# Eight shared-expert blocks of a cross-attention and mixture-of-experts layer move from their own pass into the attention iterations

## The chip, the cores and the metric

The kernel runs on one NeuronCore of a Trainium2 chip. The metric is the device time of one execution in microseconds, the median over several runs. Its engines work on instruction queues of their own: TensorE (PE, matmul and transpose into PSUM), VectorE (DVE), ScalarE (ACT), GpSimd (POOL) and SyncE (SP, which issues most DMAs). They meet through semaphores only. PSUM has eight banks of 512 fp32 values in each of 128 partitions.

## The reference

```
x: (8, 256, 512), ctx: (8, 256, 512)
x = x + xattn(layernorm(x))        # Q = xn Wq^T; scores = coef * Q ctx^T; keep the 54 largest of
                                   # each row; softmax; att ctx; Wo^T
x = x + ffn(layernorm(x))
ffn: 16 experts of inner size 352, top 6 of the softmax of x gate_w^T, weights normalised;
     y = sum_e c_e * (silu(x w1_e^T) * (x w3_e^T)) w2_e^T
     + a shared expert of inner size 704 = two halves of 352
```

All is fp32. The kernel works with pairs: each operand is a high part (fp32r) and the rest, a low part, and each product is three matmuls (high by high, high by low, low by high).

## The kernel before

The 2048 tokens are 16 tiles of 128, two to a batch. There are three parts.

**Attention.** For i from -2 to 8, `iteration(i)` of each engine holds steps of several batches: queries of batch i+2, scores of i+1, the choice of the 54 largest of batch i (`first_round`, `top_round`, `masked_probs`, VectorE), attention and output projection of i-1 (`attend`, `project`), then the second layer norm of i-1, and the router of i-2 (transposes of the normalized tokens, `logits`, softmax, top 6, `ranks`) and positions and scatter of i-3. Every result in PSUM is taken by ScalarE as the high part (`hi`, line 807) and by VectorE as the low part (`lo`, line 991). GpSimd splits the context (`split_ctx_t`, `split_ctx_n`), takes inverse roots for the layer norms (`root1`, `root2`) and issues the scatters: twelve indirect DMAs per batch, which write the normalized tokens to their experts' rows of `sorted_dram`. The normalized tokens lie in a ring of three buffers, the third of which (`xn2_last`) is in `arena`, under `ys`, `hid` and `silu` of the blocks.

**Blocks.** A block is one tile of tokens through one set of weights: transpose (`block_transpose`, line 646), `gate_up` (24 matmuls of 352 columns, line 656), Silu on ScalarE (line 870) and the product (`hidden`, line 1256) on VectorE, `hidden_transpose` (line 666), `down` (9 matmuls of 512 columns, line 677), and the taking of y. Blocks 0 to 15 are the first half of the shared expert (set 0, all 16 tiles), read back from `xn2_dram`; then come the routed blocks, expert by expert (108 in this run), and 16 for the second half of the shared expert, with the gathers that add up the routed rows. The weights of set 0 come in two parts: ScalarE and VectorE split them before iteration 5 and in iteration 8 (`first_hi_half`, `first_lo_half`). Set 1 is split in four pieces among the first blocks (`next_hi_piece`, `next_lo_piece`), and every later set by GpSimd (`split_into`, lines 1580 and 1582), after a load into `raw`.

**Between them**, here the bridge: the blocks 0 to 15, and beside them the router of the last batch, the tables of the routed blocks (`table_rows`, `tables_ready`, `rows_y`) and, on SyncE, in this order: the loads of blocks 4 to 15, each behind the transpose of the block four before, then (with `pads_ready`) 19 stores of zeros behind each expert's rows and two into `y_dram` (lines 498 to 503), the load of set 2, which waits for the last piece of set 1, and the first loads of sorted tokens (line 513).

The order on each engine is the order in which the code issues; each engine waits in it.

## Time and profile before

| | |
|---|---|
| median of 3 runs | 1285.72 us (1279.93 to 1287.42) |
| profiled execution | 1285.01 us, span 1283.1 us |
| TensorE matmul busy | 1153.5 us (90%) |
| VectorE busy | 615.2 us (48%) |
| GpSimd busy | 525.4 us (41%) |
| ScalarE busy | 302.4 us (24%) |
| mean granted TensorE clock | 0.951 |

The span is from the first to the last instruction of the profiled execution. Busy time leaves out waiting. The granted clock is the share of 2.4 GHz that TensorE was given; its two levels are 1.2 and 2.4 GHz.

### The profile page before, as it was taken

What the parts mean: (1) busy time and instruction counts of PE and PEld (TensorE: products, weight loads), DVE (VectorE), ACT (ScalarE), POOL (GpSimd) and SP (SyncE); (2) the same over time, 40 slices, a digit from 0 to 9 for tenths busy, and PEclk for the clock granted to TensorE, in tenths of its full rate; (3) what the DMA queues carried; (4) which work ended last, traced back from release to release, by engine and by line L of the source; (5) the groups of instructions that cost most, each with busy time, mean ns of one, the idle gap of its engine ahead of it and who ended that gap; (6) DMA issues with size and microseconds to landing.
All of it is one profiled execution on the core that took longest, in us unless ns stands there. A gap on an engine that the chain in (4) does not pass through costs nothing.

```text
span 1283.1 us, 24043 instructions
## 1 busy us (share of the span) xinstructions
PE 1153.5 (90%) x6894; PEld 1069.5 (83%) x6895; DVE 615.2 (48%) x1430; ACT 302.4 (24%) x562; POOL 525.4 (41%) x381
## 2 busy tenths in 40 slices
PE   4799887666997999999999999999999999998883
PEld 4788776556997999999999999999999999996772
DVE  4788888627332333333333333333333333357775
ACT  3333432232211222222122222222222222221110
POOL 3445765555004444144404404414444040037775
PEclk9889887868998999999999999999999999999996
DMA  6123535454166443344244234423442422247776
GB/s 247 50 101 115 197 141 199 175 212 165 33 225 224 163 149 98 130 144 141 82 149 149 78 137 148 149 82 141 147 143 82 149 74 79 77 134 247 245 239 192
DMA packets 74601, 187.09 MB, mean 146 GB/s; under 512 B 10448, under 2 KB 10448, under 8 KB 72000
## 3 DMA queue, kind: packets, MB, share of 16 engines
q1 hardware_dynamic: 53680, 103.80, 23.7%
q0 software_dynamic: 20880, 82.79, 18.8%
q8 instruction: 20, 0.33, 0.1%
q14 instruction: 21, 0.17, 0.0%
HBM read 115.51 MB, written 71.04 MB: 145 GB/s over the span
## 4 chain that ended last, share of the span: by engine, by line
PE 68%; issue 5%; POOL 5%; DVE 4%; DMA 4%; SPq 2%; ACT 1%; POOLq 0%; DVEq 0%; ACTq 0%
PE ps L656 36%; PE ps L677 19%; PE ps L646 4%; PE ps L666 3%; PE ps L619 3%; POOL raw L1642 2%; PE ps L608 1%; DMA tab<-y_dram,idx_now 1%; POOL x L1642 1%; DMA x<-y_dram,idx_now 1%; POOL sorted_dram L1520 1%; DMA sorted_dram<-tab 1%; DVE tail L991 1%; DVE acc L1279 1%; PE ps L569 1%
## 5 line engine op out<-in xcount | busy, mean ns | idle before, releaser
L656 PE MATMUL ps<-slots,tail 128*128 (+1 forms) x3360 | 580.4, 328 | 0.0
L656 PEld LDWEIGHTS ps<-slots,tail 128*128 128x128 f32 x3360 | 543.8, 191 | 0.0
L677 PE MATMUL ps<-slots,tail 128*128 (+1 forms) x1260 | 314.4, 394 | 10.5 <-DVE tail L991 10.2
L677 PEld LDWEIGHTS ps<-slots,tail 128*128 128x128 f32 x1260 | 233.6, 189 | 52.8 <-issue 6.9
L1580 POOL CAST slots<-raw 128x4352 fp32r<-128x4352 f32 x16 | 61.1, 3821 | 466.9 <-PE ps L677 376.5
L1256 DVE TENSOR_TENSOR arena<-arena,ps 128x352 f32<-128x352 f32 x140 | 72.7, 519 | 358.2 <-ACT arena L870 358.1
L807 ACT ACTIVATE tail<-ps 128x512 fp32r<-128x512 f32 (+2 forms) x296 | 151.3, 557 | 349.5 <-PE ps L646 320.0
L991 DVE TENSOR_TENSOR tail<-ps,tail 128x512 fp32r<-128x512 f32 (+2 forms) x296 | 178.3, 638 | 57.1 <-ACT tail L807 57.1
L870 ACT ACTIVATE arena<-ps 128x352 f32<-128x352 f32 x140 | 65.2, 466 | 458.7 <-PE ps L656 448.8
L1582 POOL TENSOR_TENSOR slots<-raw,slots 128x4352 fp32r<-128x4352 f32 x16 | 153.2, 9574 | 1.4
L1267 DVE COPY arena<-ps 128x512 f32<-128x512 f32 x108 | 74.7, 692 | 120.6 <-PE ps L677 120.6
L646 PEld LDWEIGHTS ps<-ident,arena 128*128 128x128 f32 x560 | 70.7, 144 | 44.6 <-DMA arena<-xn_dram 18.7
L646 PE MATMUL ps<-ident,arena 128*128 128x128 f32 x560 | 87.2, 278 | 22.7 <-DMA arena<-xn_dram 14.5
L1520 POOL DMA_INDIRECT sorted_dram<-xn_all,idx_now x72 | 76.5, 1062 | 24.4 <-issue 18.9
L666 PE MATMUL ps<-ident,arena 128*128 128x128 f32 x420 | 70.4, 278 | 12.1 <-DVE arena L1256 11.9
L1642 POOL DMA_INDIRECT raw<-y_dram,idx_now x64 | 65.6, 1026 | 23.9 <-issue 13.7
L619 PE MATMUL ps<-slots,tail 128*128 128x512 f32 x192 | 56.2, 458 | 10.3 <-DVE tail L991 10.3
L666 PEld LDWEIGHTS ps<-ident,arena 128*128 128x128 f32 x420 | 51.1, 143 | 13.6 <-DVE arena L1256 11.3
L619 PEld LDWEIGHTS ps<-slots,tail 128*128 128x128 f32 x192 | 42.9, 227 | 21.3 <-DVE tail L991 8.7
L1279 DVE SCALAR_TENSOR_TENSOR acc<-raw,wgt,acc 128x512 f32<-128x512 f32 (+1 forms) x64 | 47.5, 749 | 20.0 <-DMA raw<-y_dram,idx_now 18.3
L589 PE MATMUL ps<-slots 128*128 128x256 f32 x384 | 48.9, 288 | 6.4 <-DVE slots L991 6.4
L589 PEld LDWEIGHTS ps<-slots 128*128 128x128 f32 x384 | 48.3, 197 | 7.4 <-issue 5.7
(159 smaller groups left out, 746.3 us busy)
## 6 DMA issues: line engine op xcount, KB each, us to landing
arena<-sorted_dram SPq DMA_DIRECT2D x108, 256.0 KB, 2.6
y_dram<-arena SPq DMA_DIRECT2D x108, 256.0 KB, 2.1
raw<-w POOLq DMA_DIRECT2D x14, 1408.0 KB, 7.0
arena<-xn_dram SPq DMA_DIRECT2D x32, 256.0 KB, 3.7
raw<-w POOLq DMA_DIRECT2D x28, 256.0 KB, 7.5
sorted_dram<-tab SPq DMA_DIRECT2D x19, 256.0 KB, 2.0
acc<-x SPq DMA_DIRECT2D x8, 512.0 KB, 9.3
raw<-ctx_t SPq DMA_DIRECT2D x8, 512.0 KB, 3.3
```

The lines of the kernel that those rows point to most:

```text
L589: mm = pe.matmul(ps_qo[:, j, :], w, a, start=n == 0, stop=n == len(prods) - 1)
L619: mm = pe.matmul(ps_y[t], o, w, start=n == 0, stop=n == len(prods) - 1)
L646: mm = pe.transpose(ps_bx[:, c, :], xb[j][:, c * P:(c + 1) * P], ident[:, :])
L656: mm = pe.matmul(bank, a[:, c, :], slots[:, bass.ds(off + at, INNER)], start=c == 0 and part == 0 and w == 0, stop=c == KC - 1 and part == 1)
L666: mm = pe.transpose(ps_ht[:, c, :], hid[:, c * P:(c + 1) * P], ident[:, :])
L677: mm = pe.matmul(ps_y[j % 2], a[:, c, :], slots[:, bass.ds(off + at, D)], start=c == 0 and part == 0 and w == 0, stop=c == HC - 1 and part ...
L807: act.activation(dst, src, ACT.Copy).then_inc(done, 1)
L991: dve.tensor_tensor(dst, src, f32(high), ALU.subtract).then_inc(done, 1)
L1267: dve.tensor_copy(ys[j % 2], ps_y[j % 2]).then_inc(y_taken, 1)
L1520: pool.indirect_dma_start(sorted_dram[:, :], bass.IndirectOffsetOnAxis(idx_now[0][:, t, k:k + 1], 0), xn2[b % XN2S][:, t, :], None).then_i ...
L1582: pool.tensor_tensor(slots[:, at + WSET:at + SLOT], raw[:, :], f32(slots[:, at:at + WSET]), ALU.subtract)\
L1642: pool.indirect_dma_start(ring[i % RING], None, y_dram[:, :], bass.IndirectOffsetOnAxis(idx_now[j // 2][:, j % 2, k:k + 1], 0))\
```

## The change

`INSIDE` is 4: the shared blocks of set 0 for batches 0 to 3, eight tiles, run in iterations 2 to 5 on the transposed tokens that the router needs anyway, split by `shared_tokens_hi` and `shared_tokens_lo`. Eight blocks (`FIRST`) of set 0 stay in the bridge, for batches 4 to 7, written out with `bridge(n)`. Every block number of the tables goes down by eight.

PSUM is laid out anew. Banks 4 and 5 hold queries and attention, then gate and up of the blocks; banks 6 and 7 gate and up of the inside blocks, then block and hidden transposes. Banks 0 to 3 are passed on one by one among probabilities, both tiles of x, the router's tokens, logits, hidden, ranks, scores, both tiles of the projection and both results of the inside blocks, so that taking x, queries and the router's tokens is cut in halves or tiles, each with a count of its own.

The order within an iteration is new on every engine. Set 0 is loaded and split before iteration 1, its low part by GpSimd. `positions` moves from the start of VectorE's iteration to behind the logits, and on GpSimd `scatter(i-3, 0)` stands ahead of `root1(i+3)` as before, but `split_ctx_n` and `root2` ahead of both. `hid` and `silu` lie ahead of `ys` in `arena`. `ln1_apply(i+3)` ends ScalarE's iteration. Smaller edits: Wq is split in two halves, one VectorE product by a broadcast is two by a scalar, `weighed`, `cmp_e` and `shifts` use memory that exists.

Of PSUM and of each `iteration` the new lines are shown, kept ones without a sign; lines that went are left out there.

```diff
--- before.py
+++ after.py
+INSIDE = 4
+FIRST = TILES - INSIDE * TPB
-BLOCKS = TILES + ROUTED + TILES
+BLOCKS = FIRST + ROUTED + TILES
...
+        hid, at = carve(arena, at, HPAD)
+        silu, at = carve(arena, at, INNER)
         ys = [None] * 2
         for j in range(2):
             ys[j], at = carve(arena, at, D)
-        hid, at = carve(arena, at, HPAD)
-        silu, at = carve(arena, at, INNER)
...
+        tokens_in_bank = [ps[:, r, :].rearrange("p (c n) -> p c n", n=P) for r in range(4)]
+        ps_pt = ps[:, 0, :].rearrange("p (c n) -> p c n", n=SEQ)
+        ps_xt = [tokens_in_bank[0], tokens_in_bank[1]]
+        ps_x2 = [tokens_in_bank[1], tokens_in_bank[1]]
+        ps_lg = ps[:, 2, 0:TPB * EXPERTS].rearrange("p (t e) -> p t e", e=EXPERTS)
+        ps_sht = tokens_in_bank[2][:, 0:HC, :]
...
+        ps_sc = ps[:, 3, :].rearrange("p (t n) -> p t n", n=SEQ)
+        ps_proj = [ps[:, 3, :], ps[:, 0, :]]
+        ps_sy = [ps[:, 3, :], ps[:, 2, :]]
+        ps_qo = ps[:, 4:6, :].rearrange("p a (b n) -> p (a b) n", n=SEQ)
+        ps_sg = ps[:, 6, 0:INNER]
+        ps_su = ps[:, 7, 0:INNER]
+        ps_y = [ps[:, 0, :], ps[:, 3, :]]
+        ps_g = ps[:, 4, 0:INNER]
+        ps_u = ps[:, 5, 0:INNER]
+        ps_bx = ps[:, 6, :].rearrange("p (c n) -> p c n", n=P)
+        ps_ht = ps[:, 7, 0:HPAD].rearrange("p (c n) -> p c n", n=P)
...
+            iteration(-2)
+            sp.wait_ge(wo_split, 1)
             sp.dma_start(stage[:, 0:HALF_A], sw13_v[:, 0, 0:HALF_A]).then_inc(set0_in[0], 16)
+            iteration(-1)
             sp.wait_ge(first_lo, 1)
             sp.wait_ge(pads_zeroed, 1)
             sp.dma_start(stage[:, 0:W13 - HALF_A], sw13_v[:, 0, HALF_A:W13]).then_inc(set0_in[1], 16)
             load_down(stage[:, W13 - HALF_A:WSET - HALF_A], sw2_v, 0, set0_in[1])
-            iteration(BATCH - 1)
+            for i in range(0, BATCH):
+                iteration(i)
...
             def scores(b):
...
+                    reached(pe, x1_ready, 2 * (b - 2) + 1)
...
+            def transpose_x2(b, t):
+                reached(pe, xn2_ready, b * 2 + t + 1)
+                reached(pe, xt_lo, 2 * min(b + 3, BATCH - 1) + 2)
+                if b or t:
+                    reached(pe, x2_taken, 2 * b + t)
+                if b or t:
+                    reached(pe, sx_lo, min(2 * b + t, 2 * INSIDE))
+                for c in range(KC):
+                    mm = pe.transpose(ps_x2[t][:, c, :], xn2[b % XN2S][:, t, c * P:(c + 1) * P], ident[:, :])
                 mm.then_inc(x2_mm, 1)
...
+            def shared_gate_up(b, t):
+                s = 2 * b + t
+                reached(pe, sx_lo, s + 1)
+                if s == 0:
+                    reached(pe, first_lo, 2)
+                else:
+                    reached(pe, shid_ready, s)
...
+                mm.then_inc(sgu_mm, 1)
+
+            def shared_hidden(b, t):
+                s = 2 * b + t
+                reached(pe, shid_ready, s + 1)
+                reached(pe, sy_added, 2 * b)
...
+                mm.then_inc(sht_mm, 1)
+
+            def shared_down(b, t):
+                s = 2 * b + t
+                reached(pe, sht_lo_ready, s + 1)
+                if t == 0:
+                    reached(pe, sc_taken, min(b + 4, BATCH))
+                    reached(pe, x1_ready, 2 * (b + 1) + 1)
...
+                mm.then_inc(sdown_mm, 1)
...
             def iteration(i):
                 if within(i - 1):
                     transpose_probs(i - 1)
+                if within(i - 2):
+                    transpose_x2(i - 2, 0)
+                if inside(i - 3):
+                    shared_down(i - 3, 1)
+                if within(i - 1):
+                    attend(i - 1)
+                if inside(i - 2):
+                    shared_gate_up(i - 2, 0)
+                if i == BATCH:
+                    block_transpose(0, 0)
+                if within(i - 1):
+                    project(i - 1)
+                if within(i - 2):
+                    transpose_x2(i - 2, 1)
+                if inside(i - 2):
+                    shared_hidden(i - 2, 0)
+                if within(i + 1):
+                    scores(i + 1)
                 if within(i + 2):
                     transpose_x(i + 2)
+                if within(i - 3):
+                    ranks(i - 3)
                 if within(i - 2):
                     logits(i - 2)
+                if inside(i - 2):
+                    shared_gate_up(i - 2, 1)
+                    shared_down(i - 2, 0)
                 if within(i + 2):
+                    queries(i + 2, 0)
+                if inside(i - 2):
+                    shared_hidden(i - 2, 1)
+                if within(i + 2):
+                    queries(i + 2, 1)
...
+            def bridge(n):
+                block_transpose(n + 1, (n + 1) % UNROLL)
+                hidden_transpose(n - 1)
+                gate_up(n, n % UNROLL, 0)
+                down(n - 1, (n - 1) % UNROLL, 0)
+
             gate_up(0, 0, 0)
             block_transpose(1, 1)
-            transpose_x2(BATCH - 1)
+            transpose_x2(BATCH - 1, 0)
             hidden_transpose(0)
-            logits(BATCH - 1)
+            transpose_x2(BATCH - 1, 1)
             block_transpose(2, 2)
             gate_up(1, 1, 0)
+            ranks(BATCH - 2)
+            logits(BATCH - 1)
             down(0, 0, 0)
+            bridge(2)
             ranks(BATCH - 1)
+            bridge(3)
+            bridge(4)
             table_rows()
-            group(0, start=2, static=0)
-            with pe.Fori(1, TILES // UNROLL) as g:
-                group(g, static=0)
+            for n in range(5, FIRST):
+                bridge(n)
...
             def iteration(i):
                 if within(i - 1):
+                    reached(act, pt_mm, i)
+                    reached(act, o_mm, i - 1)
                     hi(pt[0], ps_pt, pt_hi)
+                if inside(i - 2):
+                    shared_tokens_hi(i - 2, 0)
                 if within(i - 2):
+                    take_x2(i - 2, 0)
                 if within(i):
                     exponent(i, 0)
                     exponent(i, 1)
+                if within(i - 1):
+                    reached(act, o_mm, i)
+                    reached(act, y_mm, 2 * (i - 1))
+                    hi(ot[0], ps_qo, o_hi)
+                if inside(i - 2):
+                    shared_silu(i - 2, 0)
+                if i == BATCH:
+                    tokens_hi(0, 0)
+                if inside(i - 2):
+                    shared_tokens_hi(i - 2, 1)
+                if within(i - 2):
+                    take_x2(i - 2, 1)
+                if inside(i - 2):
+                    shared_hidden_hi(i - 2, 0)
                 if within(i + 1):
                     take_scores(i + 1)
+                if within(i + 2):
+                    tokens_in_hi(i + 2)
+                if i == -2:
+                    hi_of_wo_and_coef()
                 if within(i - 1):
+                    ln2_apply(i - 1)
                 if within(i - 2):
                     router_exp(i - 2)
+                if inside(i - 2):
+                    shared_silu(i - 2, 1)
+                if within(i + 2):
+                    queries_hi(i + 2, 0)
+                if inside(i - 2):
+                    shared_hidden_hi(i - 2, 1)
+                if within(i + 2):
+                    queries_hi(i + 2, 1)
                 if within(i + 3):
                     ln1_apply(i + 3)
...
+            iteration(-2)
+            iteration(-1)
             first_hi_half(0)
+            iteration(0)
             first_hi_half(1)
...
             def iteration(i):
+                if within(i + 1):
+                    queries_lo(i + 1, 1)
+                if i == -1:
+                    ln1_stats(i + 3)
+                if within(i - 1):
+                    lo(pt[1], ps_pt, pt[0], pt_hi, i, pt_lo)
+                if within(i):
+                    dve.wait_ge(sc_taken, i + 1)
+                    first_round(i)
+                if inside(i - 2):
+                    shared_tokens_lo(i - 2, 0)
+                if inside(i - 3):
+                    shared_add(i - 3, 1)
+                if within(i):
+                    top_round(i, 1)
+                    top_round(i, 2)
+                if within(i - 1):
+                    lo(ot[1], ps_qo, ot[0], o_hi, i, o_lo)
+                if within(i):
+                    top_round(i, 3)
+                if inside(i - 2):
+                    shared_hid(i - 2, 0)
+                if i == BATCH:
+                    tokens_lo(0, 0)
+                if within(i):
+                    top_round(i, 4)
+                if within(i - 1):
+                    residual(i - 1)
+                if inside(i - 2):
+                    shared_tokens_lo(i - 2, 1)
+                    shared_hidden_lo(i - 2, 0)
+                if within(i - 1):
+                    norm_stats(i - 1, stats2, mv2, ve2, negm2, ln2_var)
+                if within(i):
+                    top_max(i, 5, 0)
+                    top_max(i, 5, 1)
+                    top_replace(0)
+                    top_replace(1)
+                if within(i + 2):
+                    tokens_in_lo(i + 2)
...
+                if within(i + 3) and i >= 0:
                     ln1_stats(i + 3)
                 if within(i - 3):
                     positions(i - 3, 0)
                     positions(i - 3, 1)
                 if within(i - 2):
                     router_max(i - 2)
                 if within(i):
                     top_max(i, 6, 0)
                     top_max(i, 6, 1)
+                if within(i - 3):
+                    positions(i - 3, 2)
                 if within(i):
                     masked_probs(i)
+                if within(i - 3):
+                    positions(i - 3, 3)
                 if within(i):
                     sum_inverse(i)
                 if within(i - 2):
+                    router_softmax(i - 2, 0)
+                if inside(i - 2):
+                    shared_hid(i - 2, 1)
+                if within(i - 2):
+                    router_softmax(i - 2, 1)
+                    router_softmax(i - 2, 2)
+                if inside(i - 2):
+                    shared_add(i - 2, 0)
+                if within(i - 2):
+                    router_top(i - 2, 0)
+                    router_top(i - 2, 1)
+                    router_top(i - 2, 2)
+                    router_weights(i - 2, 0)
                     router_weights(i - 2, 1)
+                if within(i + 2):
+                    queries_lo(i + 2, 0)
+                if inside(i - 2):
+                    shared_hidden_lo(i - 2, 1)
                 if within(i - 2):
                     router_weights(i - 2, 2)
...
+            add_tile(0, 0, INSIDE * TPB)
+            front(2, 2)
+            add_tile(1, 1, INSIDE * TPB + 1)
...
+            def first_lo_half(half):
+                pool.wait_ge(first_hi, half + 1)
+                src, high, low = split_piece(0, half)
+                step.alone()
+                pool.tensor_tensor(low, src, f32(high), ALU.subtract).then_inc(first_lo, 1)
+                if half == 0:
+                    pool.wait_ge(first_lo, 1)
+                    pool.memset(stage[rest:P, WSET - HALF_A - D:WSET - HALF_A], 0.0).then_inc(pads_zeroed, 1)
+                    pool.wait_ge(pads_zeroed, 1)
+
             def iteration(i):
+                if i == -1:
                     root1(i + 3)
                 if within(i):
                     split_ctx_n(i)
                 if within(i - 1):
                     root2(i - 1)
+                if within(i + 2):
+                    split_ctx_t(i + 2)
+                if i == -2:
+                    root1(i + 3)
+                if within(i - 3):
+                    scatter(i - 3, 0)
+                if within(i + 3) and i >= 0:
+                    root1(i + 3)
                 if within(i - 3):
                     scatter(i - 3, 1)
...
+            iteration(-2)
+            iteration(-1)
+            first_lo_half(0)
+            iteration(0)
+            first_lo_half(1)
+            for i in range(1, BATCH):
```

TensorE in iteration 3 before, from the transposes of the probabilities to the queries of batch 5 (`arena` holds probabilities and x, `xn_all` normalized tokens, `slots` weights, x, queries and context, `tail` probabilities and attended rows):

```order
L598 MATMUL ps<-ident,arena 128x128 x4
L578 MATMUL ps<-ident,arena 128x128 x8
L627 MATMUL ps<-ident,xn_all 128x128 x8
L569 MATMUL ps<-slots 128x256 x24
L608 MATMUL ps<-tail,slots 128x256 x24
L634 MATMUL ps<-raw_gw,x 128x16 x8
L619 MATMUL ps<-slots,tail 128x512 x24
L589 MATMUL ps<-slots 128x256 x48
```

and the same iteration with the change, to the scores of batch 4:

```order
L640 MATMUL ps<-ident,arena 128x128 x4
L679 MATMUL ps<-ident,xn_all 128x128 x4
L733 MATMUL ps<-slots,sht 128x512 x9
L652 MATMUL ps<-tail,slots 128x256 x24
L707 MATMUL ps<-slots 128x352 x24
L668 MATMUL ps<-slots,tail 128x512 x24
L679 MATMUL ps<-ident,xn_all 128x128 x4
L720 MATMUL ps<-ident,raw 128x128 x3
L600 MATMUL ps<-slots 128x256 x24
```

The scores (L569, now L600) stood between the transposes and `attend`; now `shared_down` (L733) does, and `shared_gate_up` (L707) stands between `attend` and `project`.

GpSimd in iteration 3 before, from `split_ctx_t(5)` to `split_ctx_n(3)` (`rstd` and `shift` are the outputs of `root1` and `root2`):

```order
L1483 CAST slots<-raw 128x1024
L1485 TENSOR_TENSOR slots<-raw,slots 128x1024
L1516 COPY idx_now<-idx 128x12
L1520 DMA sorted_dram<-xn_all,idx_now 35328x512 x6
L1498 TENSOR_TENSOR rstd<-ve,neghalf 128x2
L1500 TENSOR_TENSOR shift<-negm,rstd 128x2
L1492 CAST slots<-raw 128x1024
L1494 TENSOR_TENSOR slots<-raw,slots 128x1024
```

and with the change, from `split_ctx_n(3)` to `root1(6)`:

```order
L1671 CAST slots<-raw 128x1024
L1673 TENSOR_TENSOR slots<-raw,slots 128x1024
L1677 TENSOR_TENSOR rstd<-ve,neghalf 128x2
L1679 TENSOR_TENSOR shift<-negm,rstd 128x2
L1663 CAST slots<-raw 128x1024
L1665 TENSOR_TENSOR slots<-raw,slots 128x1024
L1695 COPY idx_now<-idx 128x12
L1699 DMA sorted_dram<-xn_all,idx_now 35328x512 x6
L1677 TENSOR_TENSOR rstd<-ve,neghalf 128x2
L1679 TENSOR_TENSOR shift<-negm,rstd 128x2
```

The first six DMAs of a scatter stand ahead of `root1` in both; what moved is the work ahead of them, and on VectorE the row numbers (`idx`) that they wait for.

## Rows read from the trace of the kernel before

**Rows 1.** Windows by stage: us, each engine's busy time (instructions), clock, DMA.
```profile
78.20:186.22 108.02, 94.94 (x647) 87.32 (x645) 94.51 (x347) 41.35 (x64) 66.58 (x65) 0.91 0.35 127
186.22:255.40 69.18, 48.41 (x276) 41.97 (x274) 51.92 (x203) 20.77 (x33) 41.26 (x44) 0.81 0.54 199
255.40:399.17 143.77, 112.95 (x629) 104.31 (x627) 55.79 (x132) 30.82 (x55) 37.86 (x39) 0.87 0.50 178
399.17:1283.10 883.93, 845.58 (x5008) 787.00 (x5008) 362.28 (x597) 181.47 (x375) 349.88 (x196) 0.98 0.42 138
```
**Rows 2.** Timeline of TensorE, iteration 3: start, us, group, [idle before <- releaser].
```profile
104.11 1.04 PE L627 MATMUL ps<-ident,xn_all 128*128 128x128 f32 x8
105.34 3.11 PE L569 MATMUL ps<-slots 128*128 128x256 f32 x24 [0.19 <-DVE posbase L1130]
108.40 3.13 PE L608 MATMUL ps<-tail,slots 128*128 128x256 f32 x24
111.37 1.86 PE L634 MATMUL ps<-raw_gw,x 128*128 128x16 f32 x16
115.50 7.34 PE L619 MATMUL ps<-slots,tail 128*128 128x512 f32 x24 [2.28 <-DVE tail L991]
122.68 5.91 PE L589 MATMUL ps<-slots 128*128 128x256 f32 x48
```
**Rows 3.** Timeline of TensorE, iteration 5: scores after a wait, and project.
```profile
162.36 5.43 PE L569 MATMUL ps<-slots 128*128 128x256 f32 x24 [4.25 <-DVE posbase L1130]
...
173.05 5.73 PE L619 MATMUL ps<-slots,tail 128*128 128x512 f32 x24 [0.68 <-DVE tail L991]
```
**Rows 4.** Timeline of TensorE, one steady block of the bridge.
```profile
351.75 4.09 PE L656 MATMUL ps<-slots,tail 128*128 128x352 f32 x24
355.67 2.22 PE L677 MATMUL ps<-slots,tail 128*128 128x512 f32 x9
...
358.42 1.85 PE L656 MATMUL ps<-slots,tail 128*128 128x352 f32 x10
```
**Rows 5.** Timeline of TensorE, the first block and the waits of the bridge.
```profile
255.40 6.08 PE L656 MATMUL ps<-slots,tail 128*128 128x352 f32 x24
...
273.84 0.90 PE L666 MATMUL ps<-ident,arena 128*128 128x128 f32 x3 [11.04 <-DVE arena L1256]
...
320.16 4.20 PE L677 MATMUL ps<-slots,tail 128*128 128x512 f32 x9 [5.48 <-DVE tail L991]
...
399.17 1.12 PE L646 MATMUL ps<-ident,arena 128*128 128x128 f32 x4 [7.95 <-DMA arena<-sorted_dram]
```
**Rows 6.** The page's groups: line, engine, op | busy, mean ns | idle before.
```profile
L1256 DVE TENSOR_TENSOR arena<-arena,ps 128x352 f32<-128x352 f32 x140 | 72.7, 519 | 358.2 <-ACT arena L870 358.1
L807 ACT ACTIVATE tail<-ps 128x512 fp32r<-128x512 f32 (+2 forms) x296 | 151.3, 557 | 349.5 <-PE ps L646 320.0
L991 DVE TENSOR_TENSOR tail<-ps,tail 128x512 fp32r<-128x512 f32 (+2 forms) x296 | 178.3, 638 | 57.1 <-ACT tail L807 57.1
```
**Rows 7.** Timeline of GpSimd: a scatter's start, the root behind it; a set's subtraction.
```profile
112.04 0.20 POOL L1516 COPY idx_now<-idx 128x12 int32<-128x12 int32 x1
...
121.58 0.20 POOL L1500 TENSOR_TENSOR shift<-negm,rstd 128x2 f32<-128x2 f32 x1
...
402.54 9.58 POOL L1582 TENSOR_TENSOR slots<-raw,slots 128x4352 fp32r<-128x4352 f32 x1
```
**Rows 8.** Timeline of ScalarE: a layer norm's application, and a table load.
```profile
100.79 1.52 ACT L826 ACTIVATE xn_all<-acc,shift,rstd 128x512 f32<-128x512 f32 x2 [6.81 <-POOL shift L1500]
...
279.18 0.60 ACT L807 ACTIVATE tail<-ps 128x512 fp32r<-128x512 f32 x1 [0.27 <-PE ps L646]
279.80 1.28 ACT L870 ACT_TABLE_LOAD   x1
```
**Rows 9.** Timeline of SyncE's queue: the first pads, the first sorted loads.
```profile
360.22 16.74 SPq L498 DMA_DIRECT2D sorted_dram<-tab  x16
...
393.70 1.49 SPq L513 DMA_DIRECT2D arena<-sorted_dram  x2
```

578 lines of the change are left out of this document (278 added, 300 removed).

## The prediction

> **What bounds the kernel now.** I read the windows by stage first, then TensorE's timeline inside one iteration, then its waits between attention and the routed blocks, then SyncE's queue. The windows [rows 1] show three stages. From 78.20 to 255.40 run the attention iterations 2 to 8, from 255.40 (the start of the first shared block) to 399.17 the bridge, the first 16 blocks, and from 399.17 to the end 883.93 us of blocks that the change does not touch. In that last stage TensorE runs at a granted clock of 0.98 and is the bound. In iterations 2 to 5 (78.20 to 186.22, 108.02 us) TensorE is busy 94.94 us and VectorE 94.51 us: neither waits long for the other, and only 13 us of TensorE's time are free. In iterations 6 to 8 TensorE is busy 48.41 of 69.18 us; VectorE's top-k chain bounds. In the bridge TensorE is busy 112.95 of 143.77 us, and its idle 31 us are mostly single waits [rows 5]: 11.04 us for `hidden(0)`, 5.48 us for a split behind VectorE's row arithmetic, 7.95 us for the first sorted tokens. One steady block takes 358.42 - 351.75 = 6.67 us [rows 4].
>
> So the eight shared blocks that move into iterations 2 to 5 cannot hide as a whole: their own TensorE work is four times what is free there. The gain has to come from the bridge.
>
> **Iterations 2 to 5.** Full-clock prices are from iteration 3, start to start or the duration less 0.17 us of overlap with the next group [rows 2]: eight transposes of x2 0.9, of x the same and four of probabilities half of it, scores 3.05, attend 2.95, logits 1.7, queries 5.75; project 5.6 (5.73 less the overlap, [rows 3]; the 7.34 of [rows 2] is a slow-clock instance). Added per tile: gate_up 355.67 - 351.75 = 3.92, down 2.06, hidden transpose 0.3 [rows 4]; the transposes of x2 are only split. Ranks add 0.1. A full new iteration is 33.9 us of TensorE work, iteration 2 31.8 (no second down, no ranks). VectorE had 94.51 / 4 = 23.6 us per iteration; it gains two splits of tokens, two of hidden, two products and two adds, 5 us at the page's 0.5 to 0.7 us each [rows 6], so about 28.5: TensorE is now the bound.
>
> Hand-offs that it no longer covers. At the start of an iteration `attend` needs the split of the probabilities. ScalarE takes queries (0.6), `ln1_apply` (1.5) and the probabilities (0.6) in turn, then VectorE splits (0.7) [rows 6, 8]: 3.5 us after the last query, with 2.9 us of cover (0.9 in iteration 2). That is 0.6 us, 2.6 in iteration 2. `project` waits some 0.5 us each time for the split of the attended rows, since VectorE does its first three top-k rounds before it.
>
> One wait is new. GpSimd issues `scatter(i-3, 0)` ahead of `root1(i+3)`, as before, but the row numbers for it now come late in the iteration, since `positions` waits for the logits: I put them at 29.2 us. From the copy of the numbers to the shift is 121.78 - 112.04 = 9.7 us [rows 7], so `ln1_apply` ends at 40.5 and the split at 41.8, where iteration 3 is over at about 34.5. `attend` starts 7.3 us into the next one, covered for 2.9: 4.4 us idle instead of 0.6, after iterations 3 and 4. Behind ScalarE's waiting `ln1_apply` stand the copy of the probabilities and all of VectorE's next iteration.
>
> Clock: after a wait of 4.25 us the clock in the profile is down and scores take 5.43 instead of 3.1; after 2.28 us project takes 7.34, after 0.68 us 5.73 [rows 2, 3]. I charge 2.3 us for each 4.4 us wait, 1.5 for the 2.6 us one and 0.5 in iteration 3: 6.6 us.
>
> The four come to 34.9 + 35.0 + 38.8 + 38.8 + 6.6 = **154.1 us** for 108.0, **+46.1**. Bounds: no waits at all 133.5; 176 if every iteration takes 44, as with a third of the work at the low clock of [rows 3]. I am near the low end because the waits I can name are short.
>
> ScalarE alternates Exp and Silu four times an iteration, so sixteen table loads are new. In the trace one takes 1.28 us, starts 0.02 us after the copy ahead of it and lies before the wait of its Silu [rows 8], so it delays nothing: ScalarE goes from 10.3 to 20 us of 34.5. The Trainium skill ("ScalarE: Activation LUTs", section "What ACT_TABLE_LOAD costs") says a switch costs about 2.66 us, as a drain comes with the load. By it the copy of the attended rows would be some 1.4 us late in four iterations and the sum about 5 us higher; the row shows no such drain, and I go by the row.
>
> **Start and iteration 1.** The weights of the shared set are now split early: ScalarE's two copies (2 us each by their size) and GpSimd's two subtractions, 9.58 us for 4352 columns [rows 7], so 4.7 and 4.9 for 2112 and 2240. GpSimd's first stands ahead of `split_ctx_n(0)`, `split_ctx_t(2)` and `root1(3)`, so `ln1_apply(3)` ends near 55, then ScalarE copies the second half before the probabilities of batch 0. `attend(0)` starts near 58, about as before, but VectorE's top-k of batch 1 now stands behind it, and nothing covers the splits. I take iteration 2 to start at 82 instead of 78.2: **+3.8** (bounds 0, as Wq in halves saves 4 us at the very start, and +8).
>
> **Iterations 6 to 8.** Same top-k chain; the order of waits differs by fractions: 70.5 for 69.2, **+1.3** (bounds -3 and +6).
>
> **The bridge.** Eight blocks fewer is 8 x 6.67 = 53.4 us. The 11.04 us wait goes: `hid` and `silu` no longer lie over the third buffer of normalized tokens, so no scatter is waited for; `ys` lies there now and is first used in the routed part. With the wait goes the low clock behind it (the block at 255.40 took 6.08 us for 4.09). What is late next is SyncE. It pads the sorted buffer: from 360.22 to the first sorted load at 393.70, 33.5 us with the load of set 2 between, and 5.5 more until TensorE starts at 399.17 [rows 5, 9]. Before, it got to that only at 360 because the loads of blocks 4 to 15 stood ahead; now these are 4 to 7, and `pads_ready` decides, after the last ranks and `positions`. From the new start of `gate_up(0)`: two blocks with routing between 16.5, `bridge(2)` to 23.6, positions and `pad_tab` to 27, pads to 51. The load of set 2 also needs the fourth piece of set 1, behind VectorE's 7 us of row arithmetic and `front(6)`, at about 57; 5 us of issue, 1.3 to the first sorted load, 5.5 to TensorE: **69 us** after the start of the bridge for 143.8, **-74.8**. TensorE is through with block 6 by then, so some 10 us of waiting stay at the first sorted transpose. Bounds: 58 if only its own work counted, 80 with one more wait such as the 5.48.
>
> **Behind it** nothing changes: the same blocks in other banks; set 2 is split long before its first block. 0, give or take 2.
>
> **The sum.** 1285.0 for the profiled execution (span 1283.1 and 1.9 around it) + 3.8 + 46.1 + 1.3 - 74.8 = 1261.4. The median of the runs shown is 0.7 above that execution, so **1262 us**, 1.8% faster.
>
> **The rivals.**
> *Smooth hand-offs.* The row numbers come earlier than I put them, or the probabilities' split finds cover; iterations 2 to 5 take 34.3 each at full clock: 137, so 1245. For it: queries and shared matmuls stand back to back. Against: the order on GpSimd, and the waits of VectorE for `project` tiles already now.
> *The clock falls at every hand-off (slower).* Four banks are passed on among a dozen uses, and each pass is a wait of TensorE for ScalarE and VectorE. At the low clock scores cost 1.75 times as much [rows 2, 3]. If a third of the work in iterations 2 to 5 ran so, each would take 34 x 0.75 / 3 = 8.5 us more, 44 with the waits: 176 for 108, and 1284 in all; with half of the work 12.7 more, 191 and 1299. It decides from a third on, which is nearly half of the time at the low level, a mean granted clock under 0.77; the same iterations now have 0.91 and iterations 6 to 8 0.81 [rows 1]. Against: TensorE has nearly always work queued.
> The Trainium skill ("TensorE: Matmul & The Clock Gate", section "A second HAM failure mode: psum-queue depth-cycling") describes just this, small idles at each bank change that make the clock fall and rise. The clock of 0.91 with waits of 0.2 to 4.3 us agrees in part.
> *The bridge keeps its length.* The gain there is only the eight blocks and the 11 us, as SyncE's padding, the scatters on GpSimd (three batches of 16 us after `root2(7)`) or the row arithmetic end 10 us later: 79 instead of 69, 1272.
>
> **How the numbers follow.** Forecast 0.62, smooth 0.14, longer bridge 0.10, falling clock 0.14. A measurement of this kernel tells 0.5% (6.4 us) from no change, so faster means below 1279.3. The forecast, the smooth case and the longer bridge lie below it but for 0.03; of the clock's 0.14, 0.02 lies below, 0.05 within and 0.07 above. Faster 0.85, same 0.08, slower 0.07. The range takes most of the smooth case and the longer bridge, and half of the way to the falling clock: 1242 to 1279.
>
> **What would show it.** Right: the start of `gate_up(0)` near 305 and of the first sorted transpose near 374; `attend` waiting 4 us for the probabilities' split in iterations 4 and 5 and ScalarE's `ln1_apply` for GpSimd's shift ahead of it; no wait for a scatter at the first hidden product; a wait of about 10 us at the first sorted transpose; sixteen table loads of 1.28 us more. Wrong: iterations 2 to 5 over 165 or under 142 us, a granted clock there below 0.85, or a bridge over 80 us. A routed stage other than 884 us would upset the assumption that the banks do not matter.

## The result, and the profile after

The changed kernel takes **1272.66 us** (median of 6 runs, 1271.66 to 1275.19); the kernel before took 1284.97 us beside it. The ratio is **0.9914, interval 0.9892 to 0.9936**: 0.9% faster, where 1.8% was forecast. The profiled execution has a span of 1270.3 us.

| stage, us | before | forecast | after |
|---|---|---|---|
| start of iteration 2 | 78.2 | 82.0 | 87.6 |
| iterations 2 to 5 | 108.0 | 154.1 | 147.6 |
| iterations 6 to 8 | 69.2 | 70.5 | 72.4 |
| bridge | 143.8 | 69.0 | 79.3 |
| behind it | 883.9 | 883.9 | 883.5 |

The windows by stage that answer to [rows 1] (columns as there):

```profile
87.57:235.18 147.61, 137.38 (x920) 129.22 (x919) 110.06 (x388) 72.33 (x115) 61.48 (x61) 0.97 0.27 93
235.18:307.53 72.35, 53.27 (x282) 46.48 (x281) 46.37 (x179) 18.52 (x32) 41.01 (x45) 0.76 0.46 170
307.53:386.80 79.27, 52.88 (x311) 47.51 (x310) 40.67 (x128) 20.96 (x35) 41.91 (x42) 0.83 0.86 309
386.80:1270.30 883.50, 845.41 (x5008) 787.12 (x5008) 362.71 (x597) 181.23 (x375) 350.02 (x196) 0.98 0.41 138
```

Iterations 2 to 5 run at a granted clock of 0.97 and came in below the forecast. The bridge shows what went wrong: its DMA share is 0.86 at 309 GB/s, where [rows 1] had 0.50 and 178. TensorE's timeline, with attend(0) and queries(2), the two announced waits of attend, and the end of the bridge:

```profile
46.83 8.59 PE L630 MATMUL ps<-slots 128*128 128x256 f32 x48 [6.02 <-DVE slots L1152]
60.67 5.49 PE L652 MATMUL ps<-tail,slots 128*128 128x256 f32 x24 [4.82 <-DVE tail L1152]
...
162.99 5.49 PE L652 MATMUL ps<-tail,slots 128*128 128x256 f32 x24 [3.87 <-DVE tail L1152]
...
203.00 4.58 PE L652 MATMUL ps<-tail,slots 128*128 128x256 f32 x24 [3.60 <-DVE tail L1152]
...
361.78 4.21 PE L783 MATMUL ps<-slots,tail 128*128 128x512 f32 x9 [4.79 <-DVE tail L1152]
...
386.80 1.11 PE L748 MATMUL ps<-ident,arena 128*128 128x128 f32 x4 [20.81 <-DMA arena<-sorted_dram]
```

The 11.04 us wait of [rows 5] is gone, but the first sorted transpose waits 20.81 us, not 10. SyncE's queue up to it (it answers to [rows 9]), and its waits in the same stretch:

```profile
334.92 20.51 SPq L530 DMA_DIRECT2D sorted_dram<-tab  x16
355.47 1.21 SPq L532 DMA_DIRECT2D y_dram<-tab  x2
356.88 7.77 SPq L535 DMA_DIRECT2D sorted_dram<-tab  x3
364.70 2.18 SPq L537 DMA_DIRECT2D raw<-w  x1
366.92 4.94 SPq L491 DMA_DIRECT2D raw<-w  x3
380.07 3.70 SPq L545 DMA_DIRECT2D arena<-sorted_dram  x4
```
```profile
SPq L555 <- DMA sorted_dram<-xn_all,idx_now: 5.0, 1, 5.0
...
SPq L555 <- DMA sorted_dram<-tab: 2.3, 1, 2.3
```

Sixteen pads take 20.51 us to issue where [rows 9] had 16.74, and from the end of set 2's issue (371.9) to the first sorted load 8.2 us pass, 7.3 of them in the two waits above: first for the pads to land, then for the last scatter, which GpSimd issued at 369.57. The windows of 10 us through the bridge (the last two numbers are DMA share and GB/s) say why:

```profile
317.00:327.00 10.00, 10.00 (x71) 9.45 (x70) 5.55 (x30) 4.45 (x7) 6.75 (x8) 1.00 0.79 291
327.00:337.00 10.00, 9.65 (x61) 8.53 (x60) 7.30 (x21) 2.83 (x5) 5.15 (x6) 1.00 0.38 144
337.00:347.00 10.00, 10.00 (x64) 8.87 (x63) 7.84 (x29) 3.33 (x7) 7.93 (x7) 1.00 0.93 345
347.00:357.00 10.00, 9.99 (x61) 9.28 (x59) 6.72 (x9) 2.62 (x5) 4.67 (x5) 1.00 0.82 304
357.00:367.00 10.00, 4.21 (x9) 2.81 (x9) 6.93 (x10) 1.46 (x2) 7.89 (x7) 0.66 1.03 373
367.00:377.00 10.00, 0.00 (x0) 0.00 (x0) 0.00 (x0) 0.00 (x0) 2.89 (x3) 0.66 1.02 370
377.00:387.00 10.00, 0.20 (x1) 0.21 (x2) 0.00 (x0) 0.00 (x0) 0.62 (x1) 0.50 1.01 338
```

From 337 on the DMA engines are nearly full (share 0.82 to 0.93), from 357 on full. Zero pads (19 of 256 KB), 4 MB of zeros for spare result rows, set 2 (2.2 MB), the scatters of batches 6 and 7 and the sorted loads now share 50 us. Before, 25.6 MB were spread over 144 us, and the last scatter went out at 313.14, 47 us ahead of the first pad.

### The profile page after: what moved, and what is told of

It reads as the page before. It is cut to its first block, busy times and chain, and to the rows that moved or that the text cites. A ratio compares the mean times of both kernels' runs of the same rounds, so it can differ in the third digit from the quotient of the medians.

```text
span 1270.3 us, 24034 instructions
## 1 busy us (share of the span) xinstructions
PE 1144.5 (90%) x6862; PEld 1062.5 (84%) x6863; DVE 613.8 (48%) x1453; ACT 324.4 (26%) x603; POOL 534.4 (42%) x384
## 4 chain that ended last, share of the span: by engine, by line
PE 65%; DMA 5%; issue 4%; POOL 4%; DVE 3%; SPq 2%; ACT 0%; POOLq 0%; DVEq 0%; ACTq 0%
PE ps L760 34%; PE ps L783 18%; PE ps L748 4%; PE ps L770 3%; POOL raw L1836 2%; PE ps L668 2%; DMA tab<-y_dram,idx_now 1%; DMA x<-y_dram,idx_now 1%; DMA sorted_dram<-tab 1%; PE ps L652 1%; POOL x L1836 1%; DVE acc L1471 1%; SPq L529 1%; DMA raw<-y_dram,idx_now 1%; PE ps L707 1%
## 5 line engine op out<-in xcount | busy, mean ns | idle before, releaser
L760 PE MATMUL ps<-slots,tail 128*128 (+1 forms) x3168 | 544.5, 327 | 0.0
L760 PEld LDWEIGHTS ps<-slots,tail 128*128 128x128 f32 x3168 | 510.0, 190 | 0.0
L783 PE MATMUL ps<-slots,tail 128*128 (+1 forms) x1188 | 297.5, 395 | 10.7 <-DVE tail L1152 10.7
L783 PEld LDWEIGHTS ps<-slots,tail 128*128 128x128 f32 x1188 | 221.2, 190 | 50.4 <-DVE tail L1152 10.4
L934 ACT ACTIVATE tail<-ps 128x512 fp32r<-128x512 f32 (+2 forms) x280 | 142.9, 559 | 333.1 <-PE ps L748 306.1
L1448 DVE TENSOR_TENSOR arena<-arena,ps 128x352 f32<-128x352 f32 x132 | 68.7, 521 | 329.3 <-ACT arena L1024 329.3
L1152 DVE TENSOR_TENSOR tail<-ps,tail 128x512 fp32r<-128x512 f32 (+2 forms) x280 | 168.9, 638 | 83.6 <-ACT tail L934 83.5
L748 PE MATMUL ps<-ident,arena 128*128 128x128 f32 x528 | 80.7, 276 | 34.8 <-DMA arena<-sorted_dram 20.8
L748 PEld LDWEIGHTS ps<-ident,arena 128*128 128x128 f32 x528 | 65.0, 142 | 55.8 <-DMA arena<-sorted_dram 21.5
L770 PE MATMUL ps<-ident,arena 128*128 128x128 f32 x396 | 65.6, 275 | 1.8 <-DVE arena L1448 1.8
L630 PE MATMUL ps<-slots 128*128 128x256 f32 x384 | 53.4, 302 | 12.4 <-DVE slots L1152 12.4
L668 PE MATMUL ps<-slots,tail 128*128 128x512 f32 x192 | 52.1, 433 | 9.0 <-DVE tail L1152 6.6
L668 PEld LDWEIGHTS ps<-slots,tail 128*128 128x128 f32 x192 | 40.1, 211 | 19.1 <-DVE tail L1152 7.4
L652 PE MATMUL ps<-tail,slots 128*128 128x256 f32 x192 | 35.5, 362 | 19.1 <-DVE tail L1152 19.1
```

Of the source, the lines that this page charges most:

```text
L630: mm = pe.matmul(ps_qo[:, j, :], w, a, start=n == 0, stop=n == len(prods) - 1)
L668: mm = pe.matmul(ps_proj[t], o, w, start=n == 0, stop=n == len(prods) - 1)
L748: mm = pe.transpose(ps_bx[:, c, :], xb[j][:, c * P:(c + 1) * P], ident[:, :])
L760: mm = pe.matmul(bank, a[:, c, :], slots[:, bass.ds(off + at, INNER)], start=c == 0 and part == 0 and w == 0, stop=c == KC - 1 and part == 1)
L770: mm = pe.transpose(ps_ht[:, c, :], hid[:, c * P:(c + 1) * P], ident[:, :])
L783: mm = pe.matmul(ps_y[j % 2], a[:, c, :], slots[:, bass.ds(off + at, D)], start=c == 0 and part == 0 and w == 0, stop=c == HC - 1 and part ...
```

## The experiments

**Theory:** the bridge ends when its bytes are moved. **Rivals:** GpSimd's order of the scatters, SyncE's time to issue, and, for the whole, that the moved blocks never paid. Positions below are starts in TensorE's timeline; "wait" is that at the first sorted transpose.

| kernel | ratio to before | attend(1) | down(5) | first sorted | wait |
|---|---|---|---|---|---|
| after | 0.9914 | 91.0 | 361.8 | 386.8 | 20.8 |
| e1_ypads | 0.9874 | 90.9 | 362.8 | 379.5 | 12.5 |
| e2_set2 | 0.9897 | 92.5 | 364.4 | 384.5 | 15.9 |
| e3_scatter_free | 0.9917 | 92.8 | 364.9 | 385.0 | 15.9 |
| e4_root_first | 0.9846 | 92.6 | 354.4 | 380.4 | 21.8 |
| e5_combo | 0.9695 | 92.2 | 350.5 | 356.5 | 2.1 |
| e6_start | 0.9922 | 88.9 | 360.5 | 385.6 | 20.8 |
| e9_combo_start_rows | 0.9762 | 89.0 | 345.3 | 354.9 | 7.3 |
| e13_start_rows6 | 0.9673 | 87.3 | 345.4 | 354.0 | 6.4 |
| e14_rows6 | 0.9687 | 92.6 | 347.4 | 356.8 | 7.0 |

The intervals reach 0.0022 to 0.0030 to each side, some 3 us. The same code at the start gives attend(1) at 90.7 to 92.8, so single profiles are compared by stretches.

**Bytes out of the way: e1_ypads.** In SyncE's iteration:
```
...
+                if 1 <= i <= BATCH:
+                    h = i - 1
+                    sp.dma_start(y_v[:, ROUTED - EXPERTS + 2 * h:ROUTED - EXPERTS + 2 * h + 2, :],
+                                 zeros.unsqueeze(1).broadcast_to([P, 2, D])).then_inc(padded, 16)
...
-            for half in range(2):
-                sp.dma_start(y_v[:, ROUTED - EXPERTS + half * 8:ROUTED - EXPERTS + half * 8 + 8, :],
...
```


> Change: the 4 MB of zeros for the spare rows of the routed results leave SyncE's queue behind the sorted pads and go out in eight parts of 512 KB, one in each of iterations 1 to 8. Theory (the bridge now ends when its bytes are moved: from 337 to 387 us the DMA engines are 0.8 to 1.0 busy at 300 to 370 GB/s): 4.19 MB at 0.35 MB/us are 12 us; the first sorted transpose comes 9 to 12 us earlier than 386.8, its wait falls from 20.8 to about 10, total 1259 to 1263; the iterations stay within 1 us, as DMA is not full there. Rival A (the last scatters, issued by GpSimd until 370.5, bound by GpSimd's own order): their issue does not move, first sorted load lands at 381 at the earliest, gain 0 to 3 us, 1270 to 1273. Rival B (issue time of SyncE's queue): two issues of 1.2 us go, gain 2.4 us, 1270.

From down(5) to the first sorted transpose it is 16.7 us for 25.0: 8.3 less, near the theory's 9 to 12, well over rivals A and B. The median fell by 0.4%, about 5 us, to 1266.81, less than the 1259 to 1263 expected; 4 us more stand behind the bridge in this profile (887.7 for 883.5). Why, this run does not show: the clock of that stage is 0.98 in both.

**e2_set2.** The four lines that load set 2 go behind the first `load_sorted` group.

> Change: SyncE issues the load of set 2 behind the first four sorted loads instead of ahead of them. Theory (bytes): 1.4 MB and three quarter MB, 2.2 MB in all at 0.35 MB/us, leave the time before the first sorted load: 4 to 6 us less, 1266 to 1269, and the first sorted load lands in 3 us instead of 6.7. Rival A (GpSimd's issue of the scatters bounds): the first sorted load starts at 378 to 380 as now, gain only from its shorter landing, 2 to 3 us, 1270. Rival B (SyncE's 7.1 us of issue for set 2): first sorted load 7 us earlier only if nothing else was waited for, but the trace of the kernel after shows 7.3 us of waits for landings behind this issue, so gain 0. The split of set 2 on GpSimd ends later (about 405 to 410) and must stay ahead of its first block; if not, a new wait on TensorE for it shows and eats the gain.

The stretch is 20.1 us, 4.9 less, the size that the theory had; the median is 0.2% lower, inside the interval. But the first sorted load starts only 0.9 us earlier after down(5) (17.4 us for 18.3), as rival A had it, and 4.1 us come from its landing, 2.6 us for 6.7, which both had. So this run alone does not part the theory from rival A. The first sorted loads in SyncE's queue:

```profile
381.84 3.71 SPq L542 DMA_DIRECT2D arena<-sorted_dram  x4
```

**e3_scatter_free.**
```
-                    if within(b - 1):
-                        pool.wait_ge(scattered[(b - 1) % XN2S], ((b - 1) // XN2S + 1) * (16 * TPB * TOPK))
-                    step.did(pool.tensor_copy(idx_now[0][:, :, :], idx[:, 2 * b:2 * b + 2, :]))
+                    if within(b - 2):
+                        pool.wait_ge(scattered[(b - 2) % XN2S], ((b - 2) // XN2S + 1) * (16 * TPB * TOPK))
+                    step.did(pool.tensor_copy(idx_now[b % 2][:, :, :], idx[:, 2 * b:2 * b + 2, :]))
```


> Change: GpSimd copies the row numbers of batches alternately into two buffers, so a batch's scatters wait for those of two batches before, not one. Theory (bytes): the two waits of 3.9 us on GpSimd before the scatters of batches 6 and 7 go, but the same bytes move, so the first sorted load starts at most 1 to 2 us earlier, 1271 to 1273. Rival A (GpSimd's issue order bounds the bridge): last scatter issued 4 us earlier for the wait before batch 7 (up to 8 for both), first sorted transpose 4 to 8 us earlier, 1265 to 1269.

Neither side is clean. The stretch fell by 5.0 us, which I had given to rival A. Batch 7's scatters start at 344.78 instead of 351.73 although down(5) is 3.1 us later, so 10 us earlier in the bridge, of which half reached its end. Two of its windows tell why:

```profile
327.00:337.00 10.00, 10.00 (x68) 9.36 (x67) 7.52 (x34) 3.71 (x6) 7.39 (x9) 1.00 0.63 229
...
367.00:377.00 10.00, 2.12 (x5) 1.11 (x4) 0.69 (x1) 0.00 (x0) 0.00 (x0) 0.67 1.03 371
```

The half empty 327 to 337 moved 229 GB/s for 144, 0.85 MB more or 2.4 us at 350 GB/s, and GpSimd was through while the engines stayed full to the end. That accounts for half of the 5.0 us. The theory needs this addition: bytes can also be moved forward into a hole. SyncE no longer waits for a scatter here, only 3.0 us for the pads, so GpSimd's order (rival A) has a part in the bridge's end, which this run does not separate from the bytes. The median shows no gain (0.9917), so that the 5 us reach the total is not shown by this kernel alone.

**The order on GpSimd: e4_root_first.**
```
-                if within(i - 3):
-                    scatter(i - 3, 0)
                 if within(i + 3) and i >= 0:
                     root1(i + 3)
                 if within(i - 3):
+                    scatter(i - 3, 0)
                     scatter(i - 3, 1)
```


> Change: on GpSimd root1(i+3) goes ahead of both scatters of batch i-3 instead of between them. My prediction's step: attend's waits of 3.87 and 3.60 us in iterations 4 and 5 come from this order. If so they fall to 0.3 to 0.6 us, the low clock behind them (0.92 and 0.96 in those iterations) goes back to 1.00, and iterations 4 and 5 take 34 to 35 us each instead of 40.3 and 38.9: 9 to 11 us less at the start of iteration 6; the bridge keeps its 79 us, total 1262 to 1264. Rival (the waits only show TensorE waiting for VectorE's chain, which is full): iterations 4 and 5 gain under 3 us, total 1270 to 1273. Rival 2: the gain in the iterations is given back in the bridge, as its bytes cannot move earlier: iterations 9 us shorter, bridge 3 to 9 us longer.

As expected: the waits of 3.87 and 3.60 us go, the clock from 127 to 230 us is 1.00, attend(1) to attend(5) takes 138.1 us for 147.1, and the total falls by 0.7%, 8.7 us. The bridge gave back 1 us.

**e5_combo: the four together.**

> Change: the four edits of e1_ypads, e2_set2, e3_scatter_free and e4_root_first together. In their profiles the stretch from down(5) to the first sorted transpose (25.0 us in the kernel after) fell by 8.3, 4.9 and 5.0 us with the first three, and the fourth took 9 to 10 us off iterations 4 and 5. Theory (bytes fill the DMA engines from 337 us on, and each edit takes bytes out of that time or fills the half empty 327 to 337): the three add up until TensorE's wait of 20.8 us is nearly gone, so down(5) to the first sorted transpose takes 7 to 10 us, and the total is 1272.7 - 9 - 16 = 1246 to 1250. Rival (one serial chain, the last scatter on GpSimd, with each edit only moving the same release): the three gains do not add, 15 to 20 us stay between down(5) and the first sorted transpose, total 1255 to 1259.

down(5) and the first sorted transpose:

```profile
350.45 3.91 PE L786 MATMUL ps<-slots,tail 128*128 128x512 f32 x9 [4.85 <-DVE tail L1155]
356.48 0.66 PE L751 MATMUL ps<-ident,arena 128*128 128x128 f32 x4 [2.11 <-DMA arena<-sorted_dram]
```

The stretch is 6.0 us for 25.0, a little better than expected. The three gains of 8.3, 4.9 and 5.0 add up to 18.2 and 19.0 came, so the bytes theory holds against a serial chain in which the same release is only moved. 1243.63 us, ratio 0.9695 (0.9665 to 0.9725), also better than the 1246 to 1250 expected.

**The start: e6_start.** ScalarE's `first_hi_half(1)` behind the copy of the probabilities in iteration 1, GpSimd's `first_lo_half(1)` behind `split_ctx_t(3)`, and on VectorE:
```
                     top_round(i, 1)
+                    if i == 0:
+                        tokens_in_lo(i + 2)
                     top_round(i, 2)
...
-                if within(i + 2):
+                if within(i + 2) and i != 0:
                     tokens_in_lo(i + 2)
```


> Change: the second half of the shared weights' split goes later (ScalarE copies it behind the probabilities of batch 0 in iteration 1, GpSimd subtracts it behind split_ctx_t in iteration 1), and VectorE splits the tokens of batch 2 behind the first of its plain top-k rounds in iteration 0 instead of behind all of them. Theory for the start (iteration 2 begins at 87.6 where I had 82): queries(2) waited 6.0 us for that split, which stands at 45.5, and falls to 1 to 2; attend(0) waited 4.8 us with 2 us of it for ScalarE's copy, and falls to 2.5 to 3. Iteration 2 begins at 82 to 84, total 4 to 5 us less, 1268. Rival (VectorE's top-k chain of batches 0 and 1 bounds, TensorE's waits only show it): iteration 2 begins at 86 to 88 as now, total 1271 to 1274.

attend(1) starts 3.3 to 3.9 us before that of the kernels with the same start at 92.2 to 92.8, 2.1 before that of the kernel after, and queries(2) waits 2.61 us instead of 6.02. Iteration 2 starts at 85.83, between the theory's 82 to 84 and the rival's 86 to 88, and the total is the rival's (1271.93 us, 0.9922); e13 and e14 below take it up.

**How many batches inside.** e7_inside2 sets `INSIDE = 2` and lets SyncE load blocks 8 to 11 between its zero stores; e8_before_layout is the kernel before with this alone (and the waits for the third buffer's scatters moved from the first hidden product to the first routed results):
```
-        ys = [None] * 2
-        for j in range(2):
-            ys[j], at = carve(arena, at, D)
         hid, at = carve(arena, at, HPAD)
         silu, at = carve(arena, at, INNER)
+        ys = [None] * 2
+        for j in range(2):
+            ys[j], at = carve(arena, at, D)
```


> Change, to the kernel before: only the buffers are swapped, hid and silu where ys was, ys over the third buffer of normalized tokens; no block moves. Theory: the 11.0 us wait of the first hidden product for a scatter goes, and 1 to 2 us of low clock behind it; SyncE's queue follows the blocks' progress, so its pads and the first sorted load come as much earlier: total 1285 - 12 = 1271 to 1275, which is what the whole change reached; the moved blocks by themselves then gained nothing. Rival (the scatters bound the rest as well): the wait only moves, to the first sorted tokens or to the split behind the row arithmetic, total 1280 to 1285.

1271.83 us, 0.9908 (0.9873 to 0.9943), as the theory had it: swapping three buffers gives all that the whole change gave.

> Change: the shared blocks of batches 0 and 1 alone run inside the iterations (4 blocks), 12 stay in the bridge; SyncE loads blocks 8 to 11 between its zero stores, since it could not get to these before the blocks were through. Theory (in the bridge of the kernel after, blocks are not the bound, so the blocks of batches 2 and 3 cost their full time in the iterations and bought nothing there): iterations 4 and 5 go from 40.3 + 38.9 to about 25 each, 29 us less; the bridge holds 80 us of TensorE work beside 79 us of bytes, and takes 82 to 92 for 79; total 1246 to 1256. Rival (a moved block saves its 6.67 us in the bridge and costs less inside, as the change intends): two batches back in the bridge lengthen it by 27 us, the iterations shorten by 27 or less, and the total stays at 1270 to 1275 or rises.

0.9909: neither. The bridge lost its wait, as expected, but iterations 4 and 5 did not shorten as I thought, since what held them was not their blocks:

```profile
166.03 5.49 PE L656 MATMUL ps<-tail,slots 128*128 128x256 f32 x24 [3.83 <-DVE tail L1156]
...
204.65 5.07 PE L656 MATMUL ps<-tail,slots 128*128 128x256 f32 x24 [10.57 <-DVE tail L1156]
```

38.6 us from one attend to the next with TensorE 25.7 us busy: `root1` stands behind the scatters, and these behind late row numbers, whatever TensorE does.

> Change: e7_inside2 with GpSimd's order of e4_root_first. In e7_inside2 iterations 4 and 5 took 38.6 and 29.9 us with TensorE busy only 25.5 and 24.8, and attend waited 3.8 and 10.6 us: they were held by root1 behind the scatters and not by the blocks. Theory: both take 25 to 27 us then, 15 to 17 less, and the bridge with its 12 blocks stays TensorE bound as in e7_inside2 or meets the bytes by a few us: total 1254 to 1260, below e4_root_first's 1263.4, so that with GpSimd's order mended and nothing else the blocks of batches 2 and 3 gain nothing inside. Rival (blocks inside gain): total 1264 to 1275.

0.9780 (1256.71 us): as expected in total, 0.7% under e4_root_first. But iterations 4 and 5 took 30.3 and 28.1 us, not 25 to 27, so 10.1 us less than in e7_inside2 and not 15 to 17: with less work of its own TensorE waits 2 to 3 us for VectorE at attend and at project in each of these iterations.

> Change: e5_combo with two batches inside instead of four, and SyncE's loads of blocks 8 to 11 as in e7_inside2. Theory (a block in the bridge costs its full 6.67 us once the bytes are out of the way, and less inside an iteration): iterations 4 and 5 go from 34.4 each to 26 or 27, 15 to 17 us less, the bridge holds four more blocks, 26.7 us less the 2.1 us wait that remained: 24 to 25 more. Total 1250 to 1254, 7 to 10 us above e5_combo's 1243.6. Rival (blocks 4 to 7 inside cost their full TensorE time, and only their bytes' shadow counted): iterations 4 and 5 fall by 20 us or more, total 1243 to 1248.

1256.27 us, 0.9786, above the expected range: by the ratios 12 us over e5_combo, not 7 to 10. For the same reason, iterations 4 and 5 gave 9.8 us, not 15 to 17.

> Change, to the kernel before: e8_before_layout with the edits of e1_ypads, e2_set2 and e3_scatter_free, so all but the moved blocks, the banks and the order on GpSimd (which delayed nothing there). Theory: the wait of 7.8 us at the first sorted transpose in e8_before_layout shrinks to 0 to 2, total 1262 to 1266; so e5_combo's 1243.6 is 20 us under what the same edits reach without the moved blocks, and the moved blocks are worth that only with them. Rival (blocks inside gain nothing even then): total 1243 to 1250. Rival 2: SyncE gets to the sorted pads only after block 15's load, and their 17 us of issue bound what follows whatever the bytes: the wait stays at 5 to 8, total 1269 to 1272.

1260.72 us, 0.9830: TensorE no longer waits at the first sorted transpose; the theory's end, a little better. The kernels stand together so (ratios to before; the last row keeps GpSimd's order as it was):

| batches inside | as changed | GpSimd's order mended | bytes and order mended |
|---|---|---|---|
| 4 | 0.9914 | 0.9846 | 0.9695 |
| 2 | 0.9909 | 0.9780 | 0.9786 |
| 0 (layout swapped) | 0.9908 | | 0.9830 |

**Rows of the first column are equal: the moved blocks gained nothing in this change. In the last column all that the change has beyond the layout is worth 1.35%, 17 us.** That step from 0 to 4 batches also holds the new banks and orders, GpSimd's included. The step from 2 to 4 holds the blocks alone but for SyncE's loads of blocks 8 to 11: four blocks are worth nothing in the first column and 12 us in the last. In the middle one two batches beat four: with two inside, taking the bytes out brings nothing more (0.9780 and 0.9786), as the longer bridge has room for them.

**A trap on the way: e9_combo_start_rows.** e5 with e6's edits, and the second half of the row arithmetic behind block 7.

> Change: e5_combo with the edit of e6_start, and the second half of VectorE's row arithmetic moved from in front of block 6 to behind block 7. Theory: as the DMA engines no longer hold up the end of the bridge (e5_combo left a wait of 2.1 us at the first sorted transpose), TensorE's own waits count again: the start gives 3.8 us, as in e6_start's profile (iteration 2 at 88.9 for 92.6), the wait of 4.85 us at down(5) goes to 1 or 2 with 1.7 us of low clock behind it, and a part comes back as a longer wait for the first sorted load. Total 1236 to 1240 against 1243.6. Rival (the bridge still ends with the last scatter's landing, independent of TensorE): only the start's 3.8 us or less show, and the wait at the first sorted transpose grows to 6 us or more: 1240 to 1244.

Slower than e5_combo: 1255.1 us, where 1236 to 1240 was expected. VectorE's timeline, then GpSimd's at the same time:

```profile
364.48 1.44 DVE L1604 TENSOR_TENSOR x<-idx,blocks_m 128x720 f32<-128x720 int32 x1
365.96 4.42 DVE L1607 TENSOR_TENSOR x<-x,skipped 128x720 f32<-128x720 f32 x1
370.41 0.90 DVE L1609 TENSOR_REDUCE x<-x 128x48 f32<-128x720 f32 x1
371.35 8.29 DVE L1611 TENSOR_TENSOR rows_y<-idx,x 128x48 int32<-128x48 int32 x1
```
```profile
364.70 4.91 POOL L1782 CAST slots<-raw 128x4352 fp32r<-128x4352 f32 x1 [16.98 <-DMA raw<-w]
369.70 9.88 POOL L1784 TENSOR_TENSOR slots<-raw,slots 128x4352 fp32r<-128x4352 f32 x1
```

The first half's same operations take 0.91 and 0.21 us. Here the first ends 0.8 us behind GpSimd's cast (369.6) and the second 0.1 us behind its subtraction (379.6), and `down` waits 12.49 us.

> Change: e9_combo_start_rows with the second half of the row arithmetic behind block 6 instead of block 7, so ahead of GpSimd's split of set 2. Theory (e9_combo_start_rows lost 11.6 us because two VectorE operations with both inputs in SBUF, 0.91 and 0.21 us elsewhere, took 4.42 and 8.29 us and ended with GpSimd's cast and subtraction of set 2): these take 0.9 and 0.2 us again, the wait of 12.5 us goes, total 1240 to 1244. The start's 3.8 us show as iteration 2 at 89 for 92, and either carry to the total (1238 to 1241), or come back as a longer wait for the first sorted load (1242 to 1245), since that load hangs on the last scatter and the store queue, which move with the start by the same 3.8 us only if nothing in the bridge is bound by bytes. Rival (the loss in e9_combo_start_rows came from the later rows or from the start edit itself): total stays at 1250 to 1255.

> Change: e5_combo with the second half of the row arithmetic behind block 6, and no edit at the start. It tells the row arithmetic's 4.85 us wait apart from the start. Theory: down(5) waits 1 to 2 us instead of 4.85, but the first sorted transpose waits as much longer (5 to 7 us for 2.1), since the last scatter's landing and SyncE's pads do not move: total 1242 to 1245, as e5_combo. Rival (TensorE's own work bounds the end of the bridge): 4 to 5 us less, 1238 to 1240. The difference between e13_start_rows6 and this run is what the start is worth: 3 to 4 us if it carries, under 1 if not.

With the piece behind block 6 the operations take 0.91 and 0.21 us again and the total is 1239.93 us (0.9673, 0.9650 to 0.9695): the stall was the loss, 15 us by the medians, 11 by the ratios. e14 has 1242.98 us (0.9687) beside it, as e5: the wait at down(5) fell to 1.41 us and the first sorted transpose waits 7.0 instead of 2.1, so the gain at down(5) comes back there: the last scatter is issued at 347.80, SyncE waits 3.1 us for it to land, and the first sorted load starts at 354.20. e13 less e14 is 3.1 us in the medians; the ranges of five runs overlap by 1 us (1239.15 to 1242.36, 1241.35 to 1244.18), so the start probably carries, but the intervals of the ratios do not prove it. **e13_start_rows6 is the best version found, 3.3% under before.**

## Why the prediction was right or wrong

**The bridge, the step that failed.** Forecast 69 us, measured 79.3. `pads_ready` came at +26.4 for +27. The pads were issued by +57.1 where I had +51; that did no harm, as I had put the fourth piece of set 1 at +57, and SyncE did not wait for it. From there my sum said 5 us for set 2, 1.3 to the first sorted load, 5.5 to TensorE: 11.8. Measured: 7.2, 8.2 and 6.7, so 22.1. **The failed term is "1.3 to the first sorted load"**, 6.9 of the 10.3 us that the bridge missed by; the other two terms hold the remaining 3.4. It had no row behind it. In the kernel before, the same step took 4.2 us (389.5 to 393.70), 3.2 of them a wait for the pads:

```profile
385.74 3.80 SPq L456 DMA_DIRECT2D raw<-w  x3
```
```profile
SPq L523 <- DMA sorted_dram<-tab: 3.2, 1, 3.2
```

And there the scatters had long landed. With eight blocks fewer, the last scatter goes out at +62.0, beside the pads and set 2, and my sum had no term for its landing: SyncE waits for it until +72. e1, e2, e3 and e5 took bytes from that place or moved them ahead, and the wait shrank. The third rival named this length and the total of 1272, with the scatters among its candidates; it named no DMA throughput. The Trainium skill ("DMA: Bandwidth & Descriptors", section "Specifications") puts the HBM limit of a core at about 358 GB/s; the windows above at a share of 1.0 moved 338 to 373 GB/s, up to 4% more than that. Between 307 and 387 us the queues moved 24.8 MB. At 0.35 MB/us, an estimate from these windows, that is 71 us (66 to 73 at their fastest and slowest): all of the 69 that I gave the whole bridge, with none of it left idle.

The low clock was misread too: the block at 255.40 that took 6.08 us stands ahead of the 11.04 us wait, not behind it. Without the wait it was still slow, 5.63 us here and 6.24 in e8_before_layout.

**Start.** +9.4 for +3.8. I had weighed GpSimd's and ScalarE's halves, but not that VectorE splits the tokens of batch 2 behind five more top-k rounds in iteration 0: queries(2) started at 46.83, 3.9 us later than before. e6 recovers 2 to 4 us of it.

**Iterations 2 to 5.** 147.6 for 154.1. The announced waits of 4.4 us were 3.87 and 3.60, in iterations 4 and 5, from the order on GpSimd, which e4 shows; those of attend in iterations 2 and 3 were 2.42 and 0.35 for 2.6 and 0.6. The wait of `project`, 0.5 us in each iteration, did not come: its group in these four has no idle time ahead of it. And the 6.6 us charged for the clock were too many: behind the 2.42 us wait attend ran at full clock (3.14 us), behind the other two it cost 5.49 and 4.58. Iterations 2 to 5 took 34.0, 34.4, 40.3 and 38.9 us for 36.4, 35.5, 41.1 and 41.1.

**Table loads.** Sixteen more, four before and twenty after, 1.28 us each and hidden, as the row had it:

```profile
94.21 1.03 ACT L934 ACTIVATE tail<-ps 128x1024 fp32r<-128x1024 f32 x1 [0.68 <-PE ps L652]
95.25 1.28 ACT L980 ACT_TABLE_LOAD   x1
98.05 0.47 ACT L980 ACTIVATE raw<-ps 128x352 f32<-128x352 f32 x1 [1.51 <-PE ps L707]
```

It starts 0.01 us behind the copy; the Silu then still waits 1.51 us for its matmuls.

**Clock.** The slower rival did not come: 0.97 in iterations 2 to 5, 1.00 from 127 to 230 in e4.

**Iterations 6 to 8 and the rest.** 72.4 for 70.5, inside the bounds; 883.5 for 883.9.

**The frame.** "The gain has to come from the bridge" was right, but I booked eight blocks at 53.4 us as if TensorE's work were what the bridge consists of. By the stages the eight blocks took 53.4 us of TensorE's time out of the bridge and the change put 9.4 + 39.6 + 3.2 = 52.2 us ahead of it, and e8_before_layout reaches the whole result with the buffer swap alone.

## What to carry to other kernels

When work leaves a stage, add up the bytes of that stage and divide by the rate that full windows show: below that time it will not shrink, and landing times read where fewer transfers were in flight no longer hold. Undo the small parts of a large change one by one on the old kernel; here three swapped buffers gave as much as the whole change. An operation that others wait for (here `root1`) does not belong behind a burst of issues, and stores that depend on nothing belong in the quiet part of the program.

## What was not expected of the hardware

VectorE stands still for the whole of a GpSimd instruction in some operations and not in others: a sum with both inputs in SBUF took 8.29 us for 0.21, while the split with one input in PSUM at 388.57 in the kernel after took its usual 1.16 us beside GpSimd's cast. The Trainium skill ("SBUF — State Buffer", section "Who interferes with whom") says that a VectorE instruction with two SBUF inputs contends with a GpSimd instruction that reads SBUF, over a port pair that works as an exclusive lock; e9 and e13 agree, with 8.29 us for 0.21.

It goes the other way too. A scatter's issue on GpSimd takes 0.96 us, but 1.31 to 1.99 us in six of the last 24. Each of the six begins while a VectorE operation with both inputs in SBUF runs, and ends 0.8 to 0.9 us behind it. VectorE's operations, then GpSimd's:

```profile
337.11 1.29 DVE L1503 TENSOR_TENSOR slots<-raw,slots 128x1088 fp32r<-128x1088 f32 x1 [0.48 <-ACT slots L934]
...
357.14 1.40 DVE L1598 TENSOR_TENSOR x<-idx,blocks_m 128x720 f32<-128x720 int32 x1
```
```profile
337.25 1.99 POOL L1699 DMA_INDIRECT sorted_dram<-xn_all,idx_now  x1 [0.31 <-issue]
...
357.52 1.87 POOL L1699 DMA_INDIRECT sorted_dram<-xn_all,idx_now  x1 [0.30 <-issue]
...
367.03 0.96 POOL L1699 DMA_INDIRECT sorted_dram<-xn_all,idx_now  x1 [0.30 <-issue]
```

Full DMA engines do not do it: the last one shown is issued at a share of 1.02 and takes the usual 0.96 us, and in the kernel before one took 2.04 us beside such an operation, at a share of 0.28:

```profile
301.54 2.49 DVE L1320 TENSOR_TENSOR slots<-raw,slots 128x1088 fp32r<-128x1088 f32 x2
```
```profile
301.62 2.04 POOL L1520 DMA_INDIRECT sorted_dram<-xn_all,idx_now  x1 [0.30 <-issue]
```
